# Right taps of the MLP convolution: all of them scaled by ScalarE and added by GpSimd, in pairs of tiles

## What was changed

Both tiles of a pair now get their right tap in the same way: ScalarE makes two scaled copies into `side`, which has four tiles in place of two, and GpSimd adds both to `cv` in one instruction over 512 elements for each partition. VectorE no longer has a right tap. The gate waits for GpSimd alone, and the event names are renumbered by pairs. The strings in ORDER for GpSimd, VectorE, ScalarE, TensorE and SyncE are all new, over their whole length, not in the MLP alone; below is VectorE's end as a sample.

```diff
 ORDER = {
...
-        "30233313322320222322222322211033202"
+        "32033312233203222322232222112330022"
...
-         ("xqT", [128, KT, B, T], BF16), ("back", [128, B, T], F32), ("side", [128, 2, B, T], F32)),
+         ("xqT", [128, KT, B, T], BF16), ("back", [128, B, T], F32), ("side", [128, 4, B, T], F32)),
...
         if i >= 2:
-            e.wait_ge(*c.pool.at(f"g_t2{2 * i - 3}"))
+            e.wait_ge(*c.pool.at(f"g_t2{i - 2}"))
...
         e.scalar_tensor_tensor(out=cv, in0=hp[:, :, 0:T], scalar=cwt[:, m, 0:1], in1=cv, op0=ALU.mult, op1=ALU.add).then_inc(*done(f"g_t0{m}"))
-    hp, cv = t["hp"][:, i % 2, 0], t["cv"][:, 2 * i]
-    e.wait_ge(*dve(f"g_t0{2 * i}"))
-    e.scalar_tensor_tensor(out=cv, in0=hp[:, :, 2:2 + T], scalar=cwt[:, 2 * i, 2:3], in1=cv, op0=ALU.mult, op1=ALU.add).then_inc(*done(f"g_t2{2 * i}"))
     yield
...
     def gate(i):
-        e.wait_ge(*dve(f"g_t2{2 * i}"))
-        e.wait_ge(*pool(f"g_t2{2 * i + 1}"))
+        e.wait_ge(*pool(f"g_t2{i}"))
...
-        m = 2 * i + 1
-        e.wait_ge(*pool(f"g_t2{m - 4}" if i >= 2 else "g_pad"))
-        e.activation(t["side"][:, i % 2], t["hp"][:, i % 2, 1, :, 2:2 + T], ACT.Copy, scale=k["conv_w"][:, m, 2:3]).then_inc(*done(f"g_w{m}"))
+        e.wait_ge(*pool(f"g_t2{i - 2}" if i >= 2 else "g_pad"))
+        for m in (2 * i, 2 * i + 1):
+            last = e.activation(t["side"][:, m % 4], t["hp"][:, i % 2, m % 2, :, 2:2 + T], ACT.Copy, scale=k["conv_w"][:, m, 2:3])
+        last.then_inc(*done(f"g_w{i}"))
         yield
...
-    for m in range(1, HT, 2):
-        cv = flat(t["cv"][:, m])
-        e.wait_ge(*act(f"g_w{m}"))
-        e.wait_ge(*dve(f"g_t0{m}"))
-        e.tensor_tensor(cv, cv, flat(t["side"][:, m // 2 % 2]), ALU.add).then_inc(*done(f"g_t2{m}"))
+    for i in range(HT // 2):
+        cv = flat(t["cv"][:, 2 * i:2 * i + 2])
+        e.wait_ge(*act(f"g_w{i}"))
+        e.wait_ge(*dve(f"g_t0{2 * i + 1}"))
+        e.tensor_tensor(cv, cv, flat(t["side"][:, 2 * (i % 2):2 * (i % 2) + 2]), ALU.add).then_inc(*done(f"g_t2{i}"))
         yield
```

More of the change, by code:

```diff
@@ L94 @@
         1_m1_0 1_d1_0 1_m2_0 1_m3_0 1_m1_1 1_d1_1 1_m2_1 1_m3_1 x_ve x_rs x_nm x_q3 x_k3 x_m1_0 x_d1_0 x_m2_0 x_m3_0
-        x_m1_1 x_d1_1 x_m2_1 x_m3_1 g_ve g_rs g_nm g_bk g_pad g_t21 g_t23 g_t25 g_t27 g_bkh""".split(),
+        x_m1_1 x_d1_1 x_m2_1 x_m3_1 g_ve g_rs g_nm g_bk g_pad g_t20 g_t21 g_t22 g_t23 g_bkh""".split(),
     "pos_dve": """
@@ L108 @@
         1_mx0 1_bi1 1_mx1 1_bi2 1_mx2 1_bi3 1_mx3 1_rc 1_o 1_y x_st0 x_st1 x_mv0 x_mv1 x_qr x_kr x_mx0 x_mx1 x_mx2
-        x_mx3 x_rc x_o x_y g_st0 g_st1 g_mv0 g_mv1 g_am g_cl g_rc g_hp0 g_hp1 g_t00 g_t01 g_t20 g_si0 g_hp2 g_t02
-        g_t03 g_t22 g_si1 g_hp3 g_t04 g_t05 g_t24 g_si2 g_t06 g_t07 g_t26 g_si3 g_ah0 g_clh0 g_rch0 g_ah1 g_clh1
-        g_rch1 y0 y1""".split(),
+        x_mx3 x_rc x_o x_y g_st0 g_st1 g_mv0 g_mv1 g_am g_cl g_rc g_hp0 g_hp1 g_t00 g_t01 g_si0 g_hp2 g_t02 g_t03
+        g_si1 g_hp3 g_t04 g_t05 g_si2 g_t06 g_t07 g_si3 g_ah0 g_clh0 g_rch0 g_ah1 g_clh1 g_rch1 y0 y1""".split(),
     "pos_act": """
@@ L119 @@
         1_v 1_mT0 1_ex0 1_ex1 1_ou0 1_mT1 1_ex2 1_ex3 1_ou1 1_oc x_xn0 x_xn1 x_xnT x_q1 x_k1 x_q2 x_k2 x_v x_mT0 x_mT1
-        x_ex0 x_ex1 x_ou0 x_ex2 x_ex3 x_ou1 x_oc g_xn0 g_xn1 g_q1 g_bc g_xqT g_c0 g_c1 g_w1 g_c2 g_c3 g_w3 g_th0 g_c4
-        g_c5 g_w5 g_th1 g_c6 g_c7 g_w7 g_th2 g_th3 g_ro0 g_ro1 g_hq0 g_hq1""".split(),
+        x_ex0 x_ex1 x_ou0 x_ex2 x_ex3 x_ou1 x_oc g_xn0 g_xn1 g_q1 g_bc g_xqT g_c0 g_c1 g_w0 g_c2 g_c3 g_w1 g_th0 g_c4
+        g_c5 g_w2 g_th1 g_c6 g_c7 g_w3 g_th2 g_th3 g_ro0 g_ro1 g_hq0 g_hq1""".split(),
     "pos_pool": """
@@ L139 @@
     "pool": (
-        "031p000111333013000011111111233332220110030123300330321223220222213220113001332031023122101200311323"
-        "0033211221001221301300302323322222031"
+        "30100p0131133013111100001111133323222013001023300330231223220222213220113001332031023122011231002133"
+        "0033211221001212013300032323321222032"
     ),
     "vector": (
-        "pwpp0p13pppppppp000p00p0111ww0111w033w30101000330113111w1111ww3w1131ww0w3333033w03332001311031222322"
-        "2002020312322113223222202211001211110310113320020020320300331133333300111123300220033331221121222020"
@@ L146 @@
-        "0022231333112201100222230013311212302230003332132211102211100111022320021113301130100130003320033022"
-        "30233313322320222322222322211033202"
+        "pwpp103pppppppp0p00p000p111w0w1110131w00331100111w33131w101ww301w131w0ww3303333301233001313012223222"
+        "0020201322312132232222022110021111103101213302000203203100w13333303331011213300220033331212110222220"
+        "0023221333110220013212220031311222213030003323312211122011100211102211130210103300131000023300322330"
+        "32033312233203222322232222112330022"
@@ L148 @@
     ),
     "scalar": (
[L150 to L153, removed]
+        "ppp0p1p0pp1ppp0330p10p0w131100331103133w111113220210002023w131331w3221120112100003010103130312321223"
@@ L154 @@
+        "010310321030130310320311132200311320322w200233003332133112201203203022123132110012023021230221313211"
+        "0013100022202313303321321320121101013020313020201232212112031113031031002113020210230232320321002333"
+        "023230223322321022312231203203222"
     ),
     "tensor": (
-        "0pppppppppp130p0001p130p11w0103w3w11000030310011w01111331w1w133w333333201312011212231121020201011301"
-        "2120023120130022303221013302031032131130030131313020210323132020102323320120323230210132332130210131"
@@ L158 @@
-        "2302102103220201313021232103101231020212031103032132030023123120123121331021310102120103213020320312"
-        "0310230310320221012110313321302302030223222002233123322322013222201230213000231123232322"
+        "10pppppppppp30p10030p101pw101033w11000311100w3110111w3w0031w1333w33333102131210122213121102021010011"
+        "3222013102203203023012013032013032131103030131312302003123123020102312303200323232120132332301210132"
+        "1032012130302022130132123120103101203202302103131321023003212121202131233023012102102013213010312031"
@@ L160 @@
+        "3023103130202202110311023112330203220032320022123322233223103222202312313011203233202022"
     ),
     "sync": (
-        "1w1w2111100100003331333003322222222111111000000333333222221211111000000131333330033222222223102"
+        "w11112111000000313333300w3322222221111112000000333333222222111111000000133333310033222222221302"
     ),
```

## What the kernel has to compute

```python
x = x + L0_attn(ln(x)); x = x + L0_xattn(ln(x), ctx, mask); x = x + L0_ffn(ln(x))
x = x + L1_attn(ln(x)); x = x + L1_xattn(ln(x), ctx)
x = x + _L1_ffn_ref(ln(x), w1, conv_w, conv_b, w2)

def _L1_ffn_ref(x, w1, conv_w, conv_b, w2):      # hidden width 1024
    def act_quant(x):
        scale = 127.0 / jnp.clip(jnp.max(jnp.abs(x), axis=-1, keepdims=True), 1e-05)
        return jnp.clip(jnp.round(x * scale), -128, 127) / scale
    def weight_quant(w):
        scale = 1.0 / jnp.clip(jnp.mean(jnp.abs(w)), 1e-05)
        return jnp.clip(jnp.round(w * scale), -1, 1) / scale
    ...                                          # bit_linear(x, w) = act_quant(x) @ weight_quant(w).T
    h = bit_linear(x, w1)
    h = depthwise_conv1d(h.transpose(0, 2, 1), conv_w, conv_b)   # 3 taps along the positions, padding 1
    h = h.transpose(0, 2, 1)
    h = jax.nn.silu(h)
    return bit_linear(h, w2)
```

## Baseline

| | before |
|---|---|
| device time, median of 3 | 458.51 us |
| profiled execution, device time | 461.43 us |
| profiled execution, span of the slowest core (core 4) | 459.5 us |
| spans of the other cores | 446.4 to 458.0 us |
| TensorE busy (share of the span) | 359.7 us (78%) |
| VectorE busy | 332.4 us (72%) |
| ScalarE busy | 255.7 us (56%) |
| GpSimd busy | 170.5 us (37%) |
| mean granted TensorE clock, core 4 | 0.907 |
| chain that ended last, by engine | TensorE 52%, VectorE 24%, ScalarE 11%, issue 6% |

### One profiled run, no edit

The page is one execution under the profiler, slowest core; times in us unless marked ns, Lnnn a source line. Parts: engine busy times, 40 slices in busy tenths (PEclk is TensorE's granted clock), DMA queues, the critical chain, the costliest instruction groups (busy, mean ns, idle before and its releaser), DMA issues.

```text
span 459.5 us, 8712 instructions; the slowest of 8 cores (446.4 to 459.5 us)
## 1 busy us (share of the span) xinstructions
PE 359.7 (78%) x3374; PEld 286.8 (62%) x3374; DVE 332.4 (72%) x656; ACT 255.7 (56%) x429; POOL 170.5 (37%) x325
## 2 busy tenths in 40 slices
PE   0489966835576889889998999999889987674666
PEld 0478743521454567657787788888768856563555
DVE  2636898998757788678686788366846478989853
ACT  2256312036255358937665455655556977987963
POOL 4861102717677644352333002334221332424210
PEclk9999997895598799989999799999989979887998
DMA  7994000007715300320455000354520130000002
GB/s 193 251 228 161 1 1 0 1 2 189 204 52 151 86 2 4 86 57 3 121 143 152 1 1 1 84 149 115 141 76 5 43 100 2 1 1 1 2 0 91
DMA packets 34529, 33.34 MB, mean 73 GB/s; under 512 B 6920, under 2 KB 32488, under 8 KB 34488
## 3 DMA queue, kind: packets, MB, share of 16 engines
q1 hardware_dynamic: 33816, 31.73, 26.0%
q10 hardware_dynamic: 672, 1.07, 0.9%
HBM read 12.40 MB, written 1.05 MB: 29 GB/s over the span
## 4 chain that ended last, share of the span: by engine, by line
PE 52%; DVE 24%; ACT 11%; issue 6%; DMA 4%; POOL 3%; SPq 0%; DVEq 0%; POOLq 0%; ACTq 0%
PE banks L1301 7%; PE banks L1464 6%; PE banks L1330 5%; PE banks L1338 5%; PE banks L1422 3%; PE banks L1385 3%; PE banks L1318 2%; DVE chain_arena L850 2%; PE banks L460 2%; ACT chain_arena L1129 2%; PE banks L1439 2%; ACT chain_xn L1080 2%; DMA chain_xn<-in_ctx 2%; PE banks L468 2%; PE banks L1292 2%
## 5 line engine op out<-in xcount | busy, mean ns | idle before, releaser
L771 DVE TENSOR_REDUCE chain_m<-banks 128x8 f32<-128x1024 f32 x32 | 38.9, 1220 | 20.8 <-PE banks L1330 20.6
L1696 POOL TENSOR_TENSOR chain_arena<-chain_arena 128x512 bf16<-128x512 f32 x24 | 29.0, 1217 | 29.7 <-ACT chain_arena L1113 29.6
L1330 PE MATMUL banks<-chain_arena 96*128 96x128 bf16 (+1 forms) x384 | 32.4, 235 | 6.8 <-issue 5.3
L1129 ACT ACTIVATE chain_arena<-banks 128x1024 f32<-128x1024 f32 x32 | 32.6, 1022 | 9.1 <-PE banks L1385 8.6
L1080 ACT ACTIVATE chain_xn<-chain_xa,chain_nm,chain_rs 128x256 f32<-128x256 f32 x48 | 27.6, 634 | 14.7 <-POOL chain_nm L1681 14.5
L1330 PEld LDWEIGHTS banks<-chain_arena 96*128 96x128 bf16 (+1 forms) x384 | 26.6, 106 | 13.6 <-issue 8.9
L1705 POOL CAST chain_m<-chain_m 128x16 bf16<-128x16 f32 x24 | 5.1, 213 | 80.3 <-DVE chain_m L771 80.3
L1338 PE MATMUL banks<-chain_arena,chain_va 128*32 128x128 f32 x768 | 29.0, 297 | 2.8 <-ACT chain_arena L1129 2.6
L1338 PEld LDWEIGHTS banks<-chain_arena,chain_va 128*32 128x32 f32 x768 | 21.7, 119 | 10.1 <-issue 5.1
L1385 PE MATMUL banks<-chain_arena 100*128 100x128 bf16 (+1 forms) x256 | 20.5, 225 | 9.2 <-ACT chain_arena L1129 5.6
L1675 POOL TENSOR_SCALAR chain_rv<-chain_sv 128x2 f32<-128x2 f32 x24 | 5.9, 244 | 55.8 <-DVE chain_sv L764 55.5
(11 more groups left out here) (302 smaller groups left out, 1036.8 us busy)
## 6 DMA issues: line engine op xcount, KB each, us to landing
chain_arena<-chain_arena SPq DMA_DIRECT2D x144, 128.0 KB, 2.4
chain_xn<-in_ctx SPq DMA_DIRECT2D x4, 256.0 KB, 7.2
chain_xa<-in_x SPq DMA_DIRECT2D x4, 256.0 KB, 7.9
late<-in_w1t SPq DMA_DIRECT2D x1, 1024.0 KB, 15.9
f_w2t<-in_w2t SPq DMA_DIRECT2D x1, 1024.0 KB, 17.5
out<-chain_xa SPq DMA_DIRECT2D x4, 256.0 KB, 2.3
wqkv0T<-in_wqkv0T ACTq DMA_DIRECT2D x1, 768.0 KB, 7.8
wihT<-in_whh SPq DMA_DIRECT2D x1, 768.0 KB, 7.7
```

Source lines behind the costliest of these rows:

```text
L771: e.tensor_reduce(m, s.rearrange("p (i j o t) -> p i j o t", i=2, j=KT, o=2), AX.X, ALU.max, negate=True).then_inc(*c.dve.now(f"{tag}_mx{v}"))
L1129: e.activation(flat(t["p"][:, u % 2]), flat(ps), ACT.Exp, scale=SCALE).then_inc(*done(f"{tag}_ex{u}"))
L1330: mm = e.matmul(c.ps[:, i, c0:c0 + T], t["Sq"][0:rows, h, j, b, :], t["Sk"][0:rows, h, j, b, :], start=True, stop=True)
L1696: e.tensor_tensor(flat(t["P" + name][:, 2]), flat(t["r" + name]), flat(t["P" + name][:, 1]), ALU.subtract).then_inc(*c.pool.now(f"{tag}_{n ...
```

## A guess before measuring

The prediction took VectorE and ScalarE, 2 us apart, to bound the MLP stage, with waits passing between them. It summed 458.5 us, -0.2 from the chain and about 1 for ScalarE's crowding to 459.3 us, range 452 to 466.

## Measured

Run time went up by 1.2%.

| | before | after |
|---|---|---|
| device time, median of 6 | 458.69 us (454.88 to 460.29) | 463.79 us (460.24 to 466.35) |
| ratio, 95% interval | | 1.0122 (1.007 to 1.0174) |
| profiled execution: device time, slowest span | 461.43 us, 459.5 us | 462.58 us, 460.8 us |
| VectorE, ScalarE, GpSimd busy in the profile | 332.4, 255.7, 170.5 us | 324.1, 260.8, 177.9 us |

The kernel became slower by 1.2%, about 5 us.

The account below looks back on a forecast made before the run.

Parts of the forecast that it names:

- VectorE and ScalarE both bound the stage, and moving the work moves the limit: MLP stage, 390 to 440 us: VectorE busy 45.3 of 50 us, ScalarE 43.3; the limit changes engine and is not lowered.
- ScalarE's 49 of 50 us: ScalarE's predicted busy time from 390 to 440 us, if about 12 of the 16 pairs fall there.
- VectorE's taps stand on the chain with 1.6 us: Between 404 and 440 us VectorE's right tap stands four times on the chain of waits, 0.40 us each: -1.6 us.
- The second copies are worth 0.8 us, the wider addition 0.6 us, and the sum is about nothing: On the chain: two second copies +0.8 us, last gate's longer wait for GpSimd 0.6 us; with VectorE's taps, -0.2 us.
- GpSimd's time against its idle time: GpSimd's 16 wider additions add 9.2 us to its work, of which its idle time was said to hold plenty.
- About 1 us more for ScalarE's crowding: Added to the sum for ScalarE becoming crowded in the MLP stage: about 1 us more.
- about +4 us from the busiest engine of the stage: From 390 to 440 us: ScalarE's 49 us against VectorE's old 45.3, about +4 us, less what overlaps.
- The addition's own length: GpSimd's addition of 512 elements before the gate was taken as 1416 ns, against 839 ns for the narrow one.
- The new orders can move a few us either way: Stages before the MLP, 370 us, keep their work with new turns: a few us either way, the larger uncertainty.
- The strongest way to the other side: VectorE's bursts in the MLP hold the path; two thirds of the freed 8.1 us come off: 453 us; over 1% faster, 0.28.
- its likeliest case: Whole kernel's time stays within 1% of before, chance 0.42.

## Review

### Why the direction was right and the size was not

**The main cause.** The kernel became slower by 1.2% (1.0122, 1.007 to 1.0174) because what took the place of VectorE's taps, a second copy on ScalarE and an addition of twice the width on GpSimd, stands in front of each gate and costs more there than the taps did. With the taps left out and nothing put in their place the kernel was 0.7% faster than before (0.9931, 0.9877 to 0.9985); with the copies and the wide addition, and the orders of turns of before, it was 0.8% slower (1.0083, 1.0045 to 1.0121), 4.4 us of the mean span of the cores. In it the last chain needed 45.4 us from its arrival at the MLP to its last output, before 43.1, and the chains ahead of it cost it 2.0 us before it arrived. The new orders of turns are a second cause: alone they cost 0.5%. How the two share the 1.2% is not settled, see below.

**"VectorE and ScalarE both bound the stage, and moving the work moves the limit."** Right. VectorE's 16 right taps, left out with nothing put in their place, made the kernel 0.7% faster. A second copy for each pair on ScalarE then took that back and more: 0.9931 became 1.0045. What was wrong is ScalarE's 49 of 50 us: in the kernel after it was busy for 44.3 us between 390 and 440 us, and the stage grew longer instead.

**"VectorE's taps stand on the chain with 1.6 us."** Nearly right: their removal alone took 1.9 us off the mean span (standard error 0.4), and 3.2 us by the ratio (0.69% of 458.5 us).

**"The second copies are worth 0.8 us, the wider addition 0.6 us, and the sum is about nothing."** This is the step that failed. Over the kernel without VectorE's taps, the copies alone cost 5.6 us of the mean span, the wide addition alone 5.1 us, and the two together 6.3 us. The sum counted the copies that happened to lie on one chain of waits of the kernel before (two, of 0.40 us), and the longer addition once, at the last gate. But all 16 gates have the copies and the addition in front of them, and ScalarE takes its turns in a fixed order. In the last chain's MLP it has no gap between one pair and the next but the last, and there the gates follow each other every 4.4 us with two copies and every 4.0 us with one, so each copy, 0.40 us net, moves all later turns. The forecast also set GpSimd's time against its idle time, of which it has plenty; but the gate waits for the addition, and with the orders of before it had never waited for GpSimd. With the wide addition and one copy it waited 4.3 us in all, with both copies 2.4 us, in the kernel after 2.9 us on average over the cores. In the kernel after the orders have a part in that: with them the narrow addition and VectorE's tap already made the gate wait 2.5 us. VectorE's freed 8.1 us became idle time: its wait for the gate in front of the SiLU went from 2.4 to 8.9 us on the slowest cores (5.0 us with the new orders and the work of before).

**"About 1 us more for ScalarE's crowding."** The forecast had first worked out about +4 us from the busiest engine of the stage, less what overlaps, and then put about 1 us into the sum, with no row for that size. The +4 was near what the changed work cost with the orders of before, 4.4 us. The sign of the forecast, +0.8 us in all, rests on that 1 us alone, and the measured time lies in the stated range of 452 to 466 us because the range was wide; that much was luck.

**The addition's own length** was taken as 1416 ns from another addition of 512 elements, and was 1286 ns. The wait counts from VectorE's last left tap: 0.84 us for the narrow addition, which ran beside VectorE's tap of 0.48 us, against 1.27 us with nothing of the kind beside it.

**"The new orders can move a few us either way."** They did. With the work of before they cost 0.5% (1.0047, 1.0021 to 1.0074), 2.2 us of the mean span: the first MLP starts 2.8 us earlier and the MLPs take 6.3 us longer. In the last MLP, on a core where it grew from 42.9 to 45.8 us, 2.2 us stand before the last chain's last SiLU ends, and 0.8 us behind it, where TensorE first serves another chain's transposes and second product. On top of the changed work the orders' effect is not settled: the ratio went from 1.0083 to 1.0122, whose intervals overlap, while the mean span went from 456.5 to 455.9 us. With the new orders the changed work added 1.6 us to the mean span (454.3 to 455.9), with those of before 4.4 us.

**The granted clock** was not in the forecast. In the last MLP of the kernel after it was 0.80 on average, before 0.89, and every core had a late stretch at 0.50, the lower of the clock's two levels, where before one had. Between cores of one and the same kernel (the new orders, without the extra copies) two such stretches made the last MLP 48.9 in place of 45.9 us. Of the 5.8 us by which the last MLP grew, 3.7 us stand before the last gate. Of the 2.1 us behind it, 0.2 to 0.7 us go with the new orders (on cores without a late stretch this last part takes 16.3 to 16.8 us with them, before 16.1); the rest came with the lower clock. Over whole executions the clock was no lower than before (0.918 and 0.913), so it does not account for the longer time as a whole.

**The strongest way to the other side**, that VectorE's bursts hold the path and orders that fit the freed time bring 453 us, was half true: VectorE's taps did hold some of it, but the kernel with nothing added in their place stood at 0.9931 of before, about 455.3 us. That is the most that was there to be won with those orders. The forecast of 459.3 us put the change at +0.8 us, where about 5 us were measured, and its likeliest case, within 1%, did not come.

### What to carry to other kernels

Where several chains share engines in a fixed order of turns, an operation costs its length each time it stands in front of what the next engine waits for, not only where it appears on the one chain of waits that ended last; count all its occurrences in the stage in which that engine has no gaps. Idle time of the engine that receives work says nothing on the latency that its result adds: look for who waits for the result, and what else ran in that time. Work that is moved off one of two nearly equal engines should go to neither the other one nor a slower one in front of a hand-over: here the removal was worth 0.7% and the two replacements cost 1.5%. And before two kernels are compared by one stage of one profile, the granted clock of that stage is to be compared: between cores of the same kernel it made a difference of 3 us here.

### What the runs showed of the hardware

GpSimd's wide addition holds up VectorE. With the changed work and the orders of before, core 7 (start us, us):

```profile
379.32 1.27 POOL L1781 TENSOR_TENSOR chain_arena<-chain_arena 128x512 f32<-128x512 f32 x1
379.49 1.65 DVE L1036 SCALAR_TENSOR_TENSOR chain_arena<-chain_arena 128x512 f32<-128x512 f32 x1 [1.16 <-ACT chain_arena L1250]
...
382.07 1.27 POOL L1781 TENSOR_TENSOR chain_arena<-chain_arena 128x512 f32<-128x512 f32 x1 [1.49 <-DVE chain_arena L1032]
382.56 0.81 DVE L990 TENSOR_SCALAR chain_qs<-chain_qs 128x2 f32<-128x2 f32 x1
```

The SiLU instruction takes 0.69 us as a rule (median of 16) and the two-element one 0.17 us. Here the first ends 0.55 us and the second 0.03 us after GpSimd's addition does. The Trainium skill, "SBUF — State Buffer", section "Who interferes with whom", states that VectorE and GpSimd share a pair of ports as an exclusive lock, and that a VectorE instruction with two SBUF inputs contends with a GpSimd instruction that reads SBUF. The SiLU row, with its two inputs, agrees. The same section states that VectorE in a mode with two ports contends with GpSimd too; the two-element instruction has one tensor as input, so of the two cases only that one is left for it, and the trace does not show the mode. Such stretching is a small part of the cost: from the slowest core before to the slowest after, VectorE's busy time fell by 8.3 us, and 8.1 us were removed, so it leaves no net trace there. With the orders of before it shows: the 16 SiLU instructions average 763 to 807 ns on three cores looked at, against 702 or 703 ns in the kernel before, 1 to 1.7 us in all.

It also goes the other way. The narrow addition of the kernel before starts 0.23 us into a tap of VectorE as a rule and takes 839 ns on average; with the same orders, two copies and no right tap on VectorE it takes 729 ns (721 to 742, 128 of them).

A wide addition of GpSimd is cheaper by element than a narrow one, but by less than 1286 and 839 ns suggest. In the kernel after it took 1270 ns on average where VectorE ran nothing beside it, for 512 elements, against those 729 ns for 256: 2.5 against 2.8 ns for each element of a partition.
